# A two-layer graph network on one core: unused TensorE products in the attention loop, and other waits for Pool's gathers in the second loop

**Profile.** The page is one execution under the profiler, slowest core; times in us unless marked ns, Lnnn a source line. Parts: engine busy times, 40 slices in busy tenths (PEclk is TensorE's granted clock), DMA queues, the critical chain, the costliest instruction groups (busy, mean ns, idle before and its releaser), DMA issues.

```text
span 1121.9 us, 20474 instructions
## 1 busy us (share of the span) xinstructions
PE 917.1 (82%) x4924; PEld 739.3 (66%) x4924; DVE 700.9 (62%) x2543; ACT 529.9 (47%) x1357; POOL 585.4 (52%) x597
## 2 busy tenths in 40 slices
PE   5338898898899889889988898895478887887886
PEld 2137776777777777777777777784347575766675
DVE  8617566655655565666556565655858576777684
ACT  4626445454545445454544454530835353444442
POOL 0354665655665566556556555640056455565563
PEclk9756666666666766676666666666689898999999
DMA  5871333333333433333333333321121121222221
GB/s 162 193 118 53 100 99 96 97 89 97 101 92 88 107 95 96 92 102 94 92 104 97 94 89 100 99 77 52 61 67 49 47 56 46 57 54 56 51 55 45
DMA packets 98792, 96.01 MB, mean 86 GB/s; under 512 B 36307, under 2 KB 81311, under 8 KB 98751
## 3 DMA queue, kind: packets, MB, share of 16 engines
q0 software_dynamic: 25600, 66.10, 22.4%
q1 hardware_dynamic: 73159, 29.54, 10.3%
HBM read 84.42 MB, written 11.16 MB: 85 GB/s over the span
## 4 chain that ended last, share of the span: by engine, by line
PE 38%; DVE 25%; another core or an unknown queue 15%; issue 15%; ACT 2%; DVEq 2%; DMA 1%; SPq 0%; ACTq 0%
PE ps_q L1749 9%; PE ps_r L1768 7%; PE ps_r L1908 4%; PE ps_c L1723 3%; PE ps_f L1795 2%; PE ps_s L1736 2%; PE ps_q L1891 2%; DVE sc L1036 2%; DVE wv L1424 2%; DVE prod L1030 2%; DVE fwd_reset L1423 1%; PE ps_s L1891 1%; DVE ST L1423 1%; PE ps_b L1756 1%
## 5 line engine op out<-in xcount | busy, mean ns | idle before, releaser
L761 POOL DMA_INDIRECT kv<-kv_tab,idx x416 | 414.2, 996 | 336.0 <-issue 115.0
L800 POOL DMA_INDIRECT kv<-hs_tab,idx x176 | 170.9, 971 | 185.6 <-DMA hs_tab<-qkv 65.3
L1749 PE MATMUL ps_q<-qwin,ST 128*128 128x128 f32 x832 | 207.5, 429 | 19.9 <-DVE prod L1030 17.7
L1749 PEld LDWEIGHTS ps_q<-qwin,ST 128*128 128x128 f32 x832 | 180.5, 319 | 49.9 <-issue 47.5
L1030 DVE TENSOR_TENSOR prod<-kv,ps_q 128x512 f32<-128x512 f32 (+1 forms) x128 | 74.2, 580 | 185.7 <-remote 81.6
L1523 ACT ACTIVATE S<-iota,nloc 128x128 f32<-128x128 f32 x384 | 122.1, 389 | 114.4 <-PE ps_r L1768 77.4
L1768 PEld LDWEIGHTS ps_r<-wv,S 128*128 128x128 f32 x832 | 144.9, 258 | 13.5 <-issue 12.3
L1768 PE MATMUL ps_r<-wv,S 128*128 128x137 f32 x832 | 152.4, 354 | 0.1
L1540 ACT ACTIVATE ST<-ps_s,imj 128x512 f32<-128x512 f32 (+1 forms) x128 | 76.5, 597 | 154.4 <-PE ps_s L1736 78.4
L1908 PE MATMUL ps_r<-qkv,xt 128*128 128x128 f32 x800 | 99.1, 280 | 19.2 <-issue 13.3
L1908 PEld LDWEIGHTS ps_r<-qkv,xt 128*128 128x128 f32 x800 | 94.1, 194 | 22.2 <-issue 19.4
(11 more groups left out here) (267 smaller groups left out, 1332.7 us busy)
## 6 DMA issues: line engine op xcount, KB each, us to landing
kv<-kv_tab,idx POOLq DMA_INDIRECT x416
attr_s<-in_attr SPq DMA_DIRECT2D x32, 192.0 KB
kv<-hs_tab,idx POOLq DMA_INDIRECT x176
kv_tab<-qkv SPq DMA_DIRECT2D x4, 640.0 KB, 3.4
x_tab<-x SPq DMA_DIRECT2D x32, 64.5 KB
qwin<-q_tab SPq DMA_DIRECT2D x32, 64.0 KB
xwin<-in_x SPq DMA_DIRECT2D x32, 64.0 KB
xwin<-x_tab SPq DMA_DIRECT2D x32, 64.0 KB
```

What stands on the lines that cost most here:

```text
L761: pool.indirect_dma_start(out=kv[:, b, t, :], out_offset=None, in_=kv_tab, in_offset=bass.IndirectOffsetOnAxis(ap=idx[:, b, t:t + 1], axis ...
L800: pool.indirect_dma_start(out=kv[:, j, t, 0:D], out_offset=None, in_=hs_tab, in_offset=bass.IndirectOffsetOnAxis(ap=idx[:, j, t:t + 1], ax ...
L1749: mm = M.matmul(ps_q[c % 2][:, (t - t0) * D:(t - t0 + 1) * D], ST[:, b, t, :], qwin[:, b, :], start=True, stop=True)
```

**Starting point.**

| | before |
|---|---|
| median of 3 runs | 1128.06 us |
| the profiled execution: its time, its span | 1124.03 us, 1121.9 us |
| TensorE (PE) matmuls busy | 917.1 us, 82% of the span |
| VectorE (DVE) busy | 700.9 us, 62% |
| Pool busy | 585.4 us, 52% |
| ScalarE (ACT) busy | 529.9 us, 47% |
| mean granted TensorE clock | 0.736 of full speed |

**Task.**

```python
# layer 0: attention over the incoming edges of each node, 8 heads of 16
h = relu(layernorm(x));  Q, K, V = h @ Wq + bq, h @ Wk + bk, h @ Wv + bv
scores = sum(Q[dst] * K[src], per head) * 16 ** -0.5 + edge_attr @ We + be
probs = exp(scores - segment_max(scores, dst)) / segment_sum(exp(...), dst)
x = x + segment_sum(probs * V[src], dst) @ Wo + bo
# layer 1: a normalised graph convolution between log and exp maps
h = logmap0(relu(layernorm(x))) @ W.T + b
deg = count(dst) + count(src);  dinv = max(deg, 1) ** -0.5
x = x + expmap0(segment_sum(h[src] * dinv[src] * dinv[dst], dst))
```

**Patch.** In the attention loop `stay_busy` issues 16 products per group of a bf16 tile with 512 columns whose result nobody reads, at five places of `step`. They write the second bank `ps_s[1]`; so `row_index` now has one bank, each chunk of `spread_rows` waits for ScalarE to have read the chunk before, and its four calls are spread between the others. In the second loop `gather1` no longer stops after six tiles until they have landed; instead it waits, ahead of tiles 0, 4 and 8, for sums and counts of TensorE.

```diff
+BUSY = (3, 4, 3, 3, 3)
-HALF2 = 6
+        busy_cols = rep_hi[:].rearrange("p m t -> p (m t)")[:, 0:512]
         def row_index(c):
-            return ps_s[c % 2][:, 0:w * P].rearrange("p (t e) -> p t e", e=P)
+            return ps_s[0][:, 0:w * P].rearrange("p (t e) -> p t e", e=P)
+            def keep_step1(n, t):
+                if t == 0:
+                    wait_apart(pool, s_agg1, 2 * n - 2, (s_pool0, 1))
+                if t == 4:
+                    wait_apart(pool, s_agg1, 2 * n - 1, (s_pool0, 1))
+                if t == 8:
+                    wait_apart(pool, s_cnt, CB * n + 4, (s_pool0, 1))
             def gather1(n, j):
                 wait_apart(pool, s_idx1, n + 1, (s_pool0, 1))
-                if not (known(n) and n < 2):
-                    wait_apart(pool, s_agg1, 2 * n - 2, (s_pool0, 1))
                 for t in range(T2):
-                    if t == HALF2:
-                        wait_apart(pool, s_g1[j], 8 * T2 * (n - j) + 16 * t, (s_pool0, 1))
+                    if not (known(n) and n < 2):
+                        keep_step1(n, t)
                     pool.indirect_dma_start(...)
+            def stay_busy(n):
+                for _ in range(n):
+                    M.matmul(ps_s[1][:], iota_b[:], busy_cols, start=True, stop=True)
             def spread_rows(g, b, chunks):
-                    if not (known(g) and g == 0 and c < 2):
-                        pe.wait_ge(s_sta, NCH * g + c - 1)
+                    if not (known(g) and g == 0 and c == 0):
+                        pe.wait_ge(s_sta, NCH * g + c)
             def step(g, b, edges=True, nodes=True, more=True, far=True):
                 if edges:
-                    query(g, b, (2, 3))
+                    stay_busy(BUSY[0])
+                    query(g, b, (2,))
                 if edges and more:
-                    spread_rows(g + 1, 1 - b, (2, 3))
+                    spread_rows(g + 1, 1 - b, (1,))
+                if edges:
+                    query(g, b, (3,))
+                if edges and more:
+                    spread_rows(g + 1, 1 - b, (2,))
                 if nodes:
                     window_sums(g - 1, 1 - b, edges)
                 elif edges:
                     turned_front(g)
+                if edges and more:
+                    spread_rows(g + 1, 1 - b, (3,))
                 if edges:
+                    stay_busy(BUSY[1])
                     wait_apart(pe, s_cf, g + 1, (s_part, 1))
                     ...
+                    stay_busy(BUSY[2])
                     pe.wait_ge(s_v2, g + 1)
                     ...
+                    stay_busy(BUSY[3])
                     wait_apart(pe, s_cb, g + 1, (s_part, 1))
                     ...
                 if nodes:
+                    if edges and more:
+                        stay_busy(BUSY[4])
                     pe.wait_ge(s_agn, g)
                     ...
                 if edges and more and far:
-                    spread_rows(g + 2, b, (0, 1))
+                    spread_rows(g + 2, b, (0,))
-                spread_rows(1, 1, (0, 1))
+                spread_rows(1, 1, (0,))
+                pe.wait_ge(s_oh, 2)
```

**Outcome.** The kernel now needs 3.0% more time.

Ten runs of the changed kernel have a median of 1170.26 us, against 1127.52 us for ten of the kernel before. The medians stand at a ratio of 1.038; the ratio of the fast runs alone, those within 1.5% of their kernel's fastest, is 1.0298, with a 95% interval of 1.0193 to 1.0403. The change made the kernel slower, by 2 to 4%. The profiled execution took 1165.25 us, its span is 1163.2 us, and the mean granted clock rose from 0.736 to 0.857.

The account below looks back on a forecast made before the run. TensorE, paced by its clock, was taken to bound the attention loop: 12.9 us work plus 3.5 us products is 16.4 us, 18.2 at clock 0.9, against 21.7 a group. Saving 112 us over 32 groups gave 1016 us, range 960 to 1100.

Parts of the forecast that it names:

- The second loop's new waits move Pool's gathers, not TensorE's or VectorE's work: zero, within 10 us.: Second loop: the new waits only move Pool's gathers, not TensorE's or VectorE's work; counted as zero, within 10 us.
- The saving is 3.5 us x 32 groups = 112 us.: Attention loop: a group falls from 21.7 to 18.2 us, saving 3.5 us in each of 32 groups, 112 us.
- The clock rose as forecast: Attention loop: products fill TensorE's gaps, so its clock, 0.66 in the mean, stays up for most of the group.
- the sum: Attention loop, TensorE per group: 12.9 us present work plus 3.5 us products, 16.4 us at full clock, 18.2 at 0.9.
- VectorE's and Pool's work are 13.3 and 13.1 us per group; both fit.: Attention loop: busy times of 122 and 121 of 200 us give 13.3 and 13.1 us per group; both fit.
- The slower side: Attention loop: gaps remain, clock stays 0.66, products cost net 3.2 us x 32 groups, about 1230 us; slower by over 2%: 0.14.

**Why the prediction was wrong.**

The prediction was 1016 us, 112 us faster. The kernel became 2 to 4% slower, 1170 against 1128 us in the median. Two steps failed: a cost in the second loop that was put at nothing, and a saving in the attention loop that didn't come. The first is the main cause of the slower kernel: without its stop after six gathers, Pool issues them in longer runs, TensorE's signals come late in such runs, and VectorE and ScalarE wait for them.

- **"The second loop's new waits move Pool's gathers, not TensorE's or VectorE's work: zero, within 10 us."** This is the step that failed for the outcome. With the second loop's part of the change alone, the attention loop as before, the kernel took 1171 us, 1.036 times that of before; with only the stop after six gathers put back in the changed kernel, products and all, it took 1130 us, a ratio of 0.9994. And it is the stop, not the waits: with the stop kept and the new waits added in the kernel before, the ratio is 1.0019. Without the stop Pool issues up to eight gathers in a row (and 22 at the loop's start, where the first two pairs have neither the stop nor a wait), and for as long most of TensorE's finished counts don't become known: VectorE stood for up to 6.2 us ahead of its one-hots where it had stood for up to 3.4. Its idle time grew by 1.2 us a pair, and so did the pair (18.4 to 19.6 us). I asked which work moved, and not what else Pool's stop was good for.
- **"The saving is 3.5 us x 32 groups = 112 us."** The clock rose as forecast, from 0.66 to between 0.87 and 0.89 of full speed, and TensorE's own work shrank with it. The time did not follow: with the products and the old second loop a group takes 21.9 us, as before (21.8). TensorE's clock was not what a group ends by while all gathers run. With Pool's gathers cut to 4 of 13 the products brought 2.6 us a group (17.3 against 19.9 us, 942 against 1011 us in all), not far from the 3.5 us of the sum. So the sum was about right for TensorE alone, and wrong in taking TensorE as the only pace-setter.
- **"VectorE's and Pool's work are 13.3 and 13.1 us per group; both fit."** Pool's term was mis-sized. Busy time counts 1.0 us a gather, but gathers start 1.25 us apart even in a run without waits, so 13 of them take 16.3 us. That would still have fitted the 18.2 us that the sum gave a group. What the step left out is the waits: of the chain of work that ended last before the change, 15% already stood on releasers that the profile couldn't name. That share was on the page, and was the warning.
- **The slower side was expected from gaps that keep the clock at 0.66, with 1230 us.** That the kernel did come out slower doesn't bear this path out. In the attention loop the clock rose, and the loss is in the other loop. There it fell, from 0.97 to 0.89, but that isn't the cause either: with the stop kept and the new waits added, the clock was 0.90 and the time that of before.

What sets an attention group's time with all 13 gathers stays partly open. Cutting the gathers takes away both Pool's 16.3 us and the late signals, and one more stop of Pool in that loop (group 23.3 us, 1169 us in all) freed one signal and held up another, so it doesn't separate the gathers' rate from the late signals. Whether Pool's instructions or the transfers that they start hold the signals, and where, is not shown by any run here.

**What to carry to other kernels.**

Before counting a faster engine as a gain, look up on the page how much of the chain is put down to an unknown releaser, and which matmul the waiting engine really waits for: if that matmul had ended long before, its signal is late, and more clock need not bring it sooner. A stop that looks like lost time on an idle engine (Pool after six gathers) may be what lets the others' signals through; try the removal by itself before bundling it with another change. To size Pool's gathers take the distance of their starts in a run, not their busy time.

**What the runs showed of the hardware.**

TensorE's signals come late while Pool issues indirect gathers back to back. This was counted from the trace's semaphore events, in the attention loop of the six kernels here that do all their gathers: the time from a matmul's (modelled) end to its signal, by how many gathers Pool had started in that run (a run goes on while starts are less than 1.75 us apart). For the transposes, the output product and the shifted sums:

| gathers started in the run | signals | more than 0.6 us late |
|---|---|---|
| none (over 2.6 us since the last) | about 260 | none |
| 1 or 2 | 319 | 3% and 8% |
| 3 or 4 | 472 | 59% and 66% |
| 5 | 18 | 78% |
| 6 to 9 | 77 | all |

The longest was 6.7 us late. Late signals came a median of 1.1 us after the run's last gather instruction had ended. With few gathers (4 of 13) the same signals were never more than 0.3 us late, with or without products.

It is TensorE's signals alone. In the same stretch of the same six kernels some 4400 signals of VectorE and 3500 of ScalarE, behind any number of gathers, came within 0.01 us of their instruction's end. TensorE's work is held up too in long runs: in the second loop of the kernel before (850 to 1100 us), 40 of the 45 pauses of over 0.15 us before a matmul that waits for nothing stand behind the fifth or a later gather of a run, 29 us together; in the steady second loop with one gather of 11 there is no such pause.

The Trainium skill, "Perfetto Trace Analysis", section "Tensor Engine Instruction (MATMUL, LD_WEIGHTS)", says that the end the profiler gives for a matmul is an estimate, and that the signal is pushed only when PSUM has acknowledged that all bytes are written. The trace agrees that the two are not the same: 0.01 us apart in the median with Pool quiet, and up to 6.7 us in a run of gathers.

The 16 products held the granted clock at 1.00, its higher level, over 300 us of the attention loop with few gathers. With all gathers it was 0.89 in the mean (300 to 700 us), and TensorE still stood idle behind the window sums, 9.4 us in six groups. Without products it was 0.65 to 0.67 either way.
